# Last layer of a four-layer graph network: second half of the tiles taken as two quarters, aggregation blocks reordered by target tile, last steps on two groups at once

**Trace summary.** The page is one execution under the profiler, slowest core; times in us unless marked ns, Lnnn a source line. Parts: engine busy times, 40 slices in busy tenths (PEclk is TensorE's granted clock), DMA queues, the critical chain, the costliest instruction groups (busy, mean ns, idle before and its releaser), DMA issues.

```text
span 551.5 us, 5841 instructions
## 1 busy us (share of the span) xinstructions
PE 438.1 (79%) x2190; PEld 210.0 (38%) x2195; DVE 377.6 (68%) x568; ACT 273.9 (50%) x314; POOL 161.7 (29%) x106
## 2 busy tenths in 40 slices
PE   0477889999999998556888898782365689999977
PEld 0221222233333334412555656561344213212767
DVE  5769785531101016567999999998899997596745
ACT  2375665613333112357777777725875474556100
POOL 7540554500000002126899888830000000000000
PEclk9985889999999999755899999997556699999979
DMA  8993000000000000000000000000000000000001
GB/s 304 405 422 137 2 0 1 0 1 0 1 0 1 0 1 0 0 1 1 1 1 0 1 1 1 0 1 0 1 1 0 0 1 0 2 1 1 1 0 39
DMA packets 7482, 18.35 MB, mean 33 GB/s; under 512 B 5280, under 2 KB 5408, under 8 KB 5408
## 3 DMA queue, kind: packets, MB, share of 16 engines
q1 hardware_dynamic: 6480, 17.83, 8.2%
q10 hardware_dynamic: 976, 0.17, 0.2%
HBM read 17.47 MB, written 0.52 MB: 33 GB/s over the span
## 4 chain that ended last, share of the span: by engine, by line
PE 52%; DVE 36%; issue 3%; POOL 3%; ACT 3%; DMA 1%; another core or an unknown queue 0%; ACTq 0%; DVEq 0%; POOLq 0%
PE ps L604 21%; DVE big L1259 7%; PE ps L884 4%; PE ps L693 4%; PE ps L826 4%; PE ps L704 4%; DVE big L1095 3%; DVE rowmax L986 3%; DVE ps L1289 3%; PE ps L574 2%; PE ps L830 2%; DVE big L1122 2%; PE ps L817 2%; DVE big L1109 2%; DVE big L1103 2%
## 5 line engine op out<-in xcount | busy, mean ns | idle before, releaser
L604 PE MATMUL ps<-big,ht 128*64 128x512 f32 x384 | 84.3, 594 | 0.0
L693 PE MATMUL ps<-big 128*128 128x512 f32 (+3 forms) x92 | 44.9, 597 | 20.5 <-DVE big L1109 20.4
L704 PE MATMUL ps<-big,feat 128*66 128x128 f32 (+3 forms) x368 | 58.1, 314 | 0.0
L249 POOL TENSOR_TENSOR big<-big 128x1024 f32<-128x1024 f32 x16 | 43.7, 2729 | 34.5 <-ACT big L372 34.5
L1005 DVE TENSOR_TENSOR ht<-ps,st 128x512 f32<-128x512 f32 x6 | 4.2, 692 | 69.6 <-PE ps L617 69.6
L704 PEld LDWEIGHTS ps<-big,feat 128*66 128x66 f32 x368 | 43.4, 138 | 17.9 <-issue 14.4
L464 ACT ACTIVATE big<-ps,st 128x1024 f32<-128x1024 f32 x32 | 35.6, 1114 | 29.2 <-PE ps L817 29.2
L530 PE MATMUL ps<-idf,feat 128*64 128x128 f32 (+1 forms) x64 | 12.4, 356 | 44.7 <-DVE feat L953 21.3
L986 DVE TENSOR_REDUCE rowmax<-ps 128x1 f32<-128x1024 f32 x32 | 38.1, 1222 | 12.6 <-PE ps L564 11.2
L1289 DVE SCALAR_TENSOR_TENSOR ps<-big,st 128x1024 f32<-128x1024 f32 x32 | 41.3, 1293 | 7.8 <-ACT big L464 7.0
L604 PEld LDWEIGHTS ps<-big,ht 128*64 128x64 f32 x384 | 26.9, 137 | 51.3 <-issue 51.3
(11 more groups left out here) (236 smaller groups left out, 793.5 us busy)
## 6 DMA issues: line engine op xcount, KB each, us to landing
big<-in_adj_t SPq DMA_DIRECT2D x16, 1024.0 KB, 21.3
xs<-in_x SPq DMA_DIRECT2D x1, 512.0 KB, 4.5
out<-xs SPq DMA_DIRECT2D x4, 128.0 KB, 2.0
idf<-in_ident ACTq DMA_DIRECT2D x1, 64.0 KB, 3.2
w_sb<-in_w ACTq DMA_DIRECT2D x1, 32.0 KB, 10.9
bias_sb<-in_bias ACTq DMA_DIRECT2D x1, 32.0 KB, 13.1
sel_sb<-in_sel ACTq DMA_DIRECT2D x1, 2.0 KB, 4.1
wkq<-in_w_k ACTq DMA_DIRECT2D x1, 2.0 KB, 4.3
```

The source lines that it names most:

```text
L249: nc.gpsimd.tensor_tensor(two("dist", b), two("dist", b), two("inv_s", b), ALU.mult)\
L604: last = nc.tensor.matmul(ps[h * D:(h + 1) * D, 6 + n % 2, :], src, attn[:, j, c * CH:(c + 1) * CH], start=(j == 0), stop=(j == T - 1))
L693: last = nc.tensor.matmul(ps[:, c % 2, s * P:(s + k) * P], xa[:, j * P:(j + 1) * P], xt[:, i * P:(i + k) * P], start=True, stop=True)
L704: return nc.tensor.matmul(ps[0:AUG, bank, (i % TC) * P:(i % TC + k) * P], src, w, start=first, stop=True, skip_group_check=True)
```

**Starting point.**

| | before |
|---|---|
| time of three runs, us | 551.55, 553.91, 554.8 |
| profiled execution, its own time, us | 553.34 |
| its span, us | 551.5 |
| TensorE matmuls busy | 438.1 us, 79% |
| VectorE busy | 377.6 us, 68% |
| ScalarE busy | 273.9 us, 50% |
| GpSimd busy | 161.7 us, 29% |
| mean granted TensorE clock | 0.891 |

**Task.**

```python
def _L2_gnn_ref(h, adj, W, a):            # attention layer
    Wh = h @ W
    e = leaky_relu((Wh @ a1)[:, None] + (Wh @ a2)[None, :], 0.2)
    attention = softmax(where(adj > 0, e, -9e15), axis=1)
    return elu(attention @ Wh)

def _L3_gnn_ref(x, adj, weight, bias):    # mean over neighbours, own product
    a = (adj == 1).astype(x.dtype)
    x1 = a @ x / jnp.sum(a, axis=1, keepdims=True)
    return jnp.concatenate([x1, x], axis=1) @ weight + bias
...
h = maximum(_layernorm(x), 0.0); x = x + _L2_gnn_ref(h, adj, W, a)
h = maximum(_layernorm(x), 0.0); x = x + _L3_gnn_ref(h, adj, weight, bias)
```

**Modification.** The first eight tiles stay one piece; the last eight become two pieces of four, each with its own elu, layernorm, features, product and split, and with a semaphore value of its own. In a split the three parts come first, and the own product (with residual and bias) after them. The summing matmuls are issued by single target tile; those that need only the first eight sources fill the places between the transpositions and products of the two quarters, then those of sources 8 to 11, then 12 to 15. The last four targets, whose banks hold the products of the quarters until these are read, come last with all their sources. The final scaling takes four target tiles at once for the first twelve, and two at once for the last four. The number of summing matmuls is the same.

```diff
@@ -60,6 +60,8 @@
 HT = T // 2
 R2 = 6
 AHEAD_BEST = (3, 4)
+
+ENDS = [slice(0, 8), slice(8, 12), slice(12, 16)]
 N8_AHEAD = 12
 ABSENT = 2.0 ** 60
 H_MAX = 8.1
@@ -199,7 +201,7 @@
             for j in range(T):
                 sp.dma_start(adj_stage[:, j, :], adj_t[j * P:(j + 1) * P, :]).then_inc(adj_in[j], 16)
             for q in range(NC):
-                sp.wait_ge(S["y_ready"], q + 1)
+                sp.wait_ge(S["y_ready"], 2 * q + 2)
                 sp.dma_start(out.rearrange("(t p) f -> p t f", p=P)[:, q * TC:q * TC + TC, :],
                              xs[:, q * TC:q * TC + TC, :]).then_inc(S["out_done"], 16)
             sp.wait_ge(S["out_done"], 16 * NC)
@@ -473,23 +475,22 @@
                 act.wait_ge(S["sum2_done"], HT * (h + 1))
                 nc.scalar.copy(agg_2[h], ps[:, 4 + 2 * h:6 + 2 * h, :]).then_inc(S["aggt_ready"], 1)
 
-            def elu_exponential(h):
-                act.wait_ge(S["elu_ready"], h + 1)
-                e = sq[:, h * HT:(h + 1) * HT, :]
+            def elu_exponential(n):
+                act.wait_ge(S["elu_ready"], n + 1)
+                e = sq[:, ENDS[n], :]
                 nc.scalar.activation(e, e, ACT.Exp).then_inc(S["elu_exp"], 1)
 
-            def inverse_std(h):
-
-                a = slice(h * HT, (h + 1) * HT)
-                act.wait_ge(S["var_ready"], 6 + h)
+            def inverse_std(n):
+
+                a = ENDS[n]
+                act.wait_ge(S["var_ready"], 6 + n)
                 nc.scalar.activation(st[:, 3, a], st[:, 2, a], ACT.Ln).then_inc(S["ln5_ready"], 1)
-                act.wait_ge(S["ln5_ready"], h + 1)
+                act.wait_ge(S["ln5_ready"], n + 1)
                 nc.scalar.activation(st[:, 4, a], st[:, 3, a], ACT.Exp, scale=-0.5).then_inc(S["std_ready"], 1)
 
-            def transposed_3(h):
-                for g in (2 * h, 2 * h + 1):
-                    act.wait_ge(S["tr_ready"], 8 + g + 1)
-                    nc.scalar.copy(ht[0:D, g * CH:(g + 1) * CH], ps[0:D, 4 + g, :]).then_inc(S["ht_ready"], 1)
+            def transposed_3(g):
+                act.wait_ge(S["tr_ready"], 8 + g + 1)
+                nc.scalar.copy(ht[0:D, g * CH:(g + 1) * CH], ps[0:D, 4 + g, :]).then_inc(S["ht_ready"], 1)
 
             act.wait_ge(S["wh_read"], 1)
             nc.scalar.copy(wh, by_tile(4, D)).then_inc(S["wh_set"], 1)
@@ -516,10 +517,14 @@
                     inverse_std(0)
                 if j == 13:
                     transposed_3(0)
+                    transposed_3(1)
             sums_of(1)
             elu_exponential(1)
+            elu_exponential(2)
             inverse_std(1)
-            transposed_3(1)
+            transposed_3(2)
+            inverse_std(2)
+            transposed_3(3)
 
 
         @block.tensor
@@ -840,18 +845,16 @@
                                                    agg_2[h][:, b, k * P:(k + 1) * P], idf[:, :])
                 last.then_inc(S["aggt_back"], 1)
 
-            def features_turned(h):
-                for g in (2 * h, 2 * h + 1):
-                    pe.wait_ge(S["feat_ready"], 8 + g)
-                    transposes(h_feat, g, 4 + g, D).then_inc(S["tr_ready"], 1)
-
-            def h3_product(h):
-                for g in (2 * h, 2 * h + 1):
-                    pe.wait_ge(S["ht_ready"], 8 + g + 1)
-                    for k in range(TC):
-                        t = TC * g + k
-                        last = nc.tensor.matmul(ps[:, 4 + g, k * P:(k + 1) * P], ht[:, t * P:(t + 1) * P],
-                                                w3_sb[:, :, :], start=True, stop=True)
+            def features_turned(g):
+                pe.wait_ge(S["feat_ready"], 8 + g)
+                transposes(h_feat, g, 4 + g, D).then_inc(S["tr_ready"], 1)
+
+            def h3_product(g):
+                pe.wait_ge(S["ht_ready"], 8 + g + 1)
+                for k in range(TC):
+                    t = TC * g + k
+                    last = nc.tensor.matmul(ps[:, 4 + g, k * P:(k + 1) * P], ht[:, t * P:(t + 1) * P],
+                                            w3_sb[:, :, :], start=True, stop=True)
                 last.then_inc(S["h3_ready"], 1)
 
             pe.wait_ge(S["wh_set"], 1)
@@ -873,32 +876,46 @@
                     sums_turned(0)
                 if u == T + 13:
                     features_turned(0)
+                    features_turned(1)
                 if u == T + 15:
                     h3_product(0)
-
-            def sums_3(g, j0):
-
-                for h in range(2):
-                    t = 2 * g + h
-                    for j in range(j0, j0 + 8):
-                        last = nc.tensor.matmul(ps[:, g, h * PW:(h + 1) * PW], mask8[:, j, t * P:(t + 1) * P],
-                                                parts3[:, j, :], start=(j == 0 and h == 0), stop=(j == T - 1),
-                                                skip_group_check=True)
-                if j0:
+                    h3_product(1)
+
+            def sums_3(t, sources):
+
+                g, h = t // 2, t % 2
+                for j in sources:
+                    last = nc.tensor.matmul(ps[:, g, h * CH // 2:h * CH // 2 + PW], mask8[:, j, t * P:(t + 1) * P],
+                                            parts3[:, j, :], start=(j == 0 and h == 0), stop=(j == T - 1),
+                                            skip_group_check=True)
+                if h and sources[-1] == T - 1:
                     last.then_inc(S["sum3_ready"], 1)
 
             sums_turned(1)
             pe.wait_ge(S["parts_ready"], 1)
-            for g in range(6):
-                sums_3(g, 0)
-            features_turned(1)
-            h3_product(1)
+            for t in range(0, 9):
+                if t == 8:
+                    pe.wait_ge(S["own_read"], 1)
+                sums_3(t, range(0, 8))
+            features_turned(2)
+            sums_3(9, range(0, 8))
+            h3_product(2)
+            sums_3(10, range(0, 8))
+            sums_3(11, range(0, 8))
+            features_turned(3)
             pe.wait_ge(S["parts_ready"], 2)
-            for g in range(6):
-                sums_3(g, 8)
-            for g in (6, 7):
-                sums_3(g, 0)
-                sums_3(g, 8)
+            sums_3(0, range(8, 12))
+            sums_3(1, range(8, 12))
+            h3_product(3)
+            for t in range(2, 12):
+                sums_3(t, range(8, 12))
+            pe.wait_ge(S["parts_ready"], 3)
+            for t in range(12):
+                sums_3(t, range(12, T))
+            for t in range(12, T):
+                if t == 12:
+                    pe.wait_ge(S["own_read"], 3)
+                sums_3(t, range(T))
 
 
         @block.vector
@@ -1299,64 +1316,77 @@
                                        X, ALU.add))
                 step(dve.reciprocal(st[:, 0, a], st[:, 0, a]))
 
-            def weigh(h):
-
-                a = slice(h * HT, (h + 1) * HT)
-                step(dve.tensor_tensor(xc[:, a, :].rearrange("p (c k) f -> p k c f", c=2),
-                                       ps[:, 4 + 2 * h, :].rearrange("p (k c f) -> p k c f", k=TC, c=2),
-                                       st[:, 0, a].rearrange("p (c k) -> p k c", c=2).unsqueeze(3)
-                                       .to_broadcast([P, TC, 2, D]), ALU.mult))
+            def weigh(n):
+
+                a = ENDS[n]
+                if n == 0:
+                    step(dve.tensor_tensor(xc[:, a, :].rearrange("p (c k) f -> p k c f", c=2),
+                                           ps[:, 4, :].rearrange("p (k c f) -> p k c f", k=TC, c=2),
+                                           st[:, 0, a].rearrange("p (c k) -> p k c", c=2).unsqueeze(3)
+                                           .to_broadcast([P, TC, 2, D]), ALU.mult))
+                else:
+                    step(dve.tensor_tensor(xc[:, a, :],
+                                           ps[:, 6, :].rearrange("p (k c f) -> p k c f", k=TC, c=2)[:, :, n - 1, :],
+                                           over_features(st[:, 0, a], TC), ALU.mult))
                 dve.tensor_scalar(sq[:, a, :], xc[:, a, :], 0.0, None, ALU.min).then_inc(S["elu_ready"], 1)
 
-            def add_positive(h):
-                a = slice(h * HT, (h + 1) * HT)
+            def add_positive(n):
+                a = ENDS[n]
                 step(dve.scalar_tensor_tensor(xs[:, a, :], xc[:, a, :], 0.0, xs[:, a, :], ALU.max, ALU.add))
 
-            def add_negative(h):
-                a = slice(h * HT, (h + 1) * HT)
-                v.wait_ge(S["elu_exp"], h + 1)
+            def add_negative(n):
+                a = ENDS[n]
+                v.wait_ge(S["elu_exp"], n + 1)
                 step(dve.scalar_tensor_tensor(xs[:, a, :], sq[:, a, :], -1.0, xs[:, a, :], ALU.add, ALU.add))
 
-            def mean(h):
-                a = slice(h * HT, (h + 1) * HT)
+            def mean(n):
+                a = ENDS[n]
                 step(dve.tensor_reduce(st[:, 0, a], xs[:, a, :], X, ALU.add))
```

(78 more changed lines are left out.)

**Estimate beforehand.** The prediction took the last 35 us to be bound by TensorE's 256 summing matmuls and its waits. Idle 3.4 plus clock 3.6 minus hand-overs 0.8 gave 6.2 us less: 553.9 to 547.7 us, range 545.5 to 551.0.

**After the run.** The kernel now needs 1.0% less time.

| | before | after |
|---|---|---|
| median time, us (4 runs each) | 552.73 | 546.28 |
| lowest and highest, us | 549.5 and 554.8 | 543.98 and 547.97 |
| span of the profiled execution, us | 551.5 | 542.2 |
| TensorE matmuls busy, us | 438.1 | 434.0 |
| VectorE busy, us | 377.6 | 376.7 |

The ratio after to before is 0.9898, with a 95% interval of 0.9862 to 0.9934: the kernel became about 1% faster, 3.7 to 7.6 us.

The account below looks back on a forecast made before the run.

Parts of the forecast that it names:

- the clock term: Second-half sums on TensorE: 3.6 us of slow clock goes, 160 matmuls taking 16.42 us and not 12.8 us.
- The idle stretch: TensorE's stop from 528.03 to 531.45 us, while VectorE splits the second half: these 3.4 us go.
- The clock follows from the idle stretch: After TensorE's stop before the 160 sums: the idleness lowers the granted clock to 0.50 at first, later 1.00.
- Its price: Slow clock over the 160 sums: at 80 ns each they need 12.8 us, not 16.42, so 3.6 us goes.
- The hand-overs: VectorE's quarter splits to TensorE: each later split arrives within half a microsecond of use; 0.8 us given back for waits.
- The last steps: VectorE's end: final group keeps its shape, wider steps serve only groups off the path; no term in the sum.
- The way to the other side: VectorE late at several hand-overs, clock falls twice at 3.6 us each, about 557 us; slower by over 0.5%: chance 0.03.
- The split ahead of the own product: VectorE's split in the second half: shortened by putting the own product behind it; no size of its own given.
- The total: Whole kernel: 6.2 us less, from 553.9 to 547.7 us; faster by over 0.5%: chance 0.90.

**Why the prediction was right.**

The prediction was 547.7 us (545.5 to 551.0), 6.2 us less than before, by three terms: 3.4 us of idle TensorE, 3.6 us of a lowered clock behind it, and 0.8 us given back. Measured were 546.28 us, ratio 0.9898 (0.9862 to 0.9934), and in the traces a stage 5.59 us shorter. The direction and the mechanism were right; the clock term was too large, 3.6 us where 2.74 us were lost.

**The main cause: TensorE's stop is filled.** Before, TensorE stood still for 3.44 us while VectorE split the second half of the tiles, and then did its last 160 summing matmuls partly at half clock, in 16.42 us. After, sums that need only the first eight source tiles stand between the steps of the two quarters; one wait of 0.30 us is left, the clock stays at 1.00, and the same matmuls run at 85.5 ns each. That is 3.37 us of waits and 2.74 us of clock, less 0.5 us. With the quarters kept but TensorE's order put back, the stage took 31.61 us, against 33.62 before and 28.03 after: only 2.0 of the 5.6 us were left. And in the kernel before, without quarters, the three parts split ahead of the own product shortened the stage by 1.9 us on their own. By this comparison the quarters bring next to nothing without the interleaving; they make it possible, since a first set of features is ready at 519.1 us, just when 72 sums are done.

**The idle stretch: right.** The prediction had TensorE's stop of 3.4 us go. The wait of 3.44 us went, and with it one of 0.23 us ahead of the products that the sum had not counted. One wait of 0.30 us came in their place, which makes 3.37 us net.

**The clock follows from the idle stretch: right.** With 40 matmuls of 126 columns put into the idle stretch of the kernel before, and no sum started earlier, the 160 sums took 13.88 us in place of 16.42, at a granted clock of 1.00. The Trainium skill says on the page "TensorE: Matmul & The Clock Gate", section "What's actually happening", that the array's default is the throttled state, and activity releases it. The trace agrees, with 0.50 granted at the start of the 160 after the stop, and 1.00 when the stop is filled.

**Its price: mis-sized.** The prediction took 80 ns for a matmul at full clock, from 50 matmuls counted in a stretch of 4.0 us, and so 160 x 0.080 = 12.8 us and a loss of 3.6 us. The rate on the chain of waits is 85.5 ns: 8.21 us for 96 before, 13.00 us for 152 after. So 160 need 13.7 us, and the clock had cost 2.74 us, which fits the 5.4 us that the sums spent at half clock. The first of these two durations was at hand, in the same rows as the 16.42 us. Counting what touches a stretch counts the pieces at its edges too, and overlapping matmuls make that worse: each of these is on record for about 245 ns, so some three more than the 47 that fit into 4.0 us at 85.5 ns touch the stretch. The Trainium skill, page "TensorE: Matmul & The Clock Gate", section "Back-to-back issue gap", has a formula for an isolated matmul at full clock, columns / 2.4 + 2.5 ns; the estimate from it for 193 columns is 82.9 ns, and the measured 85.5 ns decides.

**The hand-overs: right in kind.** The prediction said that each split arrives within half a microsecond of its use, and gave back 0.8 us for waits. The first quarter's split came 0.30 us late; the second's was done at 527.29 us, some 1.6 us ahead of its use (an estimate, from 40 sums at 85.5 ns behind 525.50 us). The waits came to 0.30 us; another 0.5 us went into transpositions and products that now stand in four places. In sum that is the 0.8 us, though not all of it was waiting. A four-tile step of VectorE, taken as 0.38 us from half of a row of 0.76 us for two, took 0.42 to 0.43 us; the two had overlapped in that row, and the difference made TensorE wait at no other place.

**The last steps: right.** The prediction held the wider final steps to be off the path. With one group at a time throughout, the stage took 28.04 us against 28.03. I doubted this before that run and expected 0.8 us more, because I took 1.37 us for a group where one follows the other after 1.20 us.

**The way to the other side: mispriced.** The prediction feared several stops of TensorE and two falls of the clock at 3.6 us each. With TensorE's order put back there were three stops, of 0.67, 0.98 and 0.67 us, and the clock fell once, for 1.44 us: that kernel lost most of the gain and was still 2.0 us shorter in its stage than the kernel before.

**The split ahead of the own product: a larger share than the words gave it.** Alone, in the kernel before, it shortened the stage by 1.9 us: 0.73 us of wait and 1.17 us of clock. This is one profile; its times (ratio 0.9982, interval 0.9951 to 1.0014) do not show the gain, and neither do those of the filled stop (0.9983, 0.995 to 1.0017).

**The total.** The measured medians differ by 6.45 us and the stage by 5.59 us. The interval holds both. Three profiles of the kernel before entered the stage at 515.55, 516.20 and 511.35 us, while the stage itself took 33.62, 33.61 and 33.73 us, so the rest is best put down to spread from ahead of it and not to the change. With the last steps taken one group at a time, where the stage was just as short, the medians differed by only 4.0 us (547.23 against 551.25, ratio 0.9922). That the 6.2 us forecast came so close to the 6.45 us measured is partly luck: the spread made up for the mis-sized term.

**What to carry to other kernels.**

Where TensorE waits for a split or a normalization, look for matmuls that are already free to run and put them between the small steps of the waiting chain; a wait there costs its own length and then half-rate matmuls behind it, here 2.74 us behind 3.44 us. Cutting the producer into pieces is worth little until TensorE's queue is reordered to use the pieces: here pieces and the new split order together brought 2.0 of 5.6 us, and the split order alone 1.9 us. Take a rate from the duration of a long group on the chain, not from a count in a short stretch, and compare a change at the end of a long kernel by the duration of its own stage, since the start of that stage moved by 5 us between executions of the same code.

**What the runs showed of the hardware that I had not expected.**

- Stops of less than 1 us lowered the clock too, and what stops cost in clock is not in proportion to their length. Behind one wait of 3.44 us the 160 matmuls lost 2.74 us (5.4 us of them at half clock); behind one of 2.71 us they lost 1.57 us (2.9 us at half clock); behind three waits of 0.67, 0.98 and 0.67 us with short work between them they lost 1.44 us (2.9 us at half clock). Behind 2.40 us of filler and 1.20 us of idleness they lost 0.2 us and the clock was granted at 1.00 throughout, and behind one wait of 0.30 us they lost nothing. Only the first and the last of these kinds of stop were profiled more than once.
- For one and the same code that cost was steady in this stage: 16.42, 16.41 and 16.53 us in three executions, although the stage began at times up to 4.85 us apart.
- Earlier in the same three executions the clock was not steady. Between 56 and 60 us it was granted 0.62, 0.54 and 1.00, and between 68 and 72 us 0.66, 0.73 and 1.00; the first layer's sums, behind this, started at 84.4, 85.0 and 79.9 us. The Trainium skill ("TensorE: Matmul & The Clock Gate", section "What's actually happening") describes the number of slow matmuls as run-variable; these early stretches agree, and the last stage does not show it. The clock is not all of the 5 us: one VectorE step (line 1035), which took 1.69 and 1.82 us in the two late executions and 0.20 us in the early one, stands ahead of that. Why they differ was not tried.
